# The second normalisation of the state in L3_attn: from VectorE to GpSimd, one slot sooner

**Profile.** One profiled execution on the slowest core, in us unless ns is written; L12 is line 12 of the kernel. 1 busy time (PEld: TensorE's weight loads), 2 busy tenths in 40 slices (PEclk: granted clock), 3 DMA queues, 4 the chain that ended last, 5 costly groups with the idle time before them and its releaser, 6 DMA issues. The chain is left out here.

```text
span 1711.5 us, 42342 instructions
## 1 busy us (share of the span) xinstructions
PE 1607.3 (94%) x14925; PEld 1210.5 (71%) x14925; DVE 1392.4 (81%) x4075; ACT 1237.8 (72%) x4825; POOL 777.9 (45%) x992
## 2 busy tenths in 40 slices
PE   8999999999989999789999999788899999999998
PEld 7886568999955556546667888556555677888877
DVE  6777887787899889888878787698899877777775
ACT  4557997666599999559993444386799767787775
POOL 2335882000166788357762111121677544445455
PEclk9999999999988799899999999889999999999999
DMA  9001000000000000000000000214000000111200
GB/s 303 1 2 40 2 2 2 2 2 2 2 2 2 2 2 2 1 1 2 2 2 2 2 2 2 95 56 191 2 2 2 2 2 14 50 50 51 68 21 26
DMA packets 16001, 43.28 MB, mean 25 GB/s; under 512 B 5680, under 2 KB 9008, under 8 KB 13872
## 3 DMA queue, kind: packets, MB, share of 16 engines
q1 hardware_dynamic: 15792, 40.58, 6.7%
HBM read 29.04 MB, written 11.53 MB: 24 GB/s over the span
## 5 line engine op out<-in xcount | busy, mean ns | idle before, releaser
L1894 POOL TENSOR_TENSOR a_probs<-a_probs,a_rinv 128x512 f32<-128x512 f32 (+1 forms) x288 | 272.4, 947 | 163.0 <-DVE a_rinv L1740 159.0
L1506 ACT ACTIVATE a_probs<-bank,a_negmax 128x128 f32<-128x128 f32 x896 | 326.4, 437 | 18.4 <-DVE a_negmax L1705 14.7
L1894 POOL TENSOR_TENSOR c_probs<-c_probs,c_rinv 128x512 f32<-128x512 f32 x192 | 200.2, 1043 | 187.3 <-DVE c_rinv L1740 184.1
L1506 ACT ACTIVATION_READ_ACCUMULATOR a_probs<-bank,a_negmax 128x1 f32 x896 | 240.8, 277 | 0.0
L1294 PEld LDWEIGHTS bank<-const,a_probs 128*128 128x128 f32 x1024 | 116.8, 145 | 115.0 <-issue 95.9
L1943 POOL TENSOR_TENSOR a_rstd<-a_ve,neg_half 128x1 f32<-128x1 f32 x128 | 70.6, 551 | 274.4 <-DVE a_ve L1793 273.2
L1294 PE MATMUL bank<-const,a_probs 128*128 128x128 f32 x1024 | 175.9, 291 | 2.2 <-DVE a_r L1771 1.0
L1709 DVE TENSOR_REDUCE a_negmax<-bank 128x4 f32<-128x512 f32 x192 | 130.1, 679 | 17.9 <-PE bank L1265 17.8
L1276 PE MATMUL bank<-state_t,w_L_ffn 128*128 128x128 f32 x1024 | 135.9, 276 | 0.0
L1747 DVE COPY a_probs_t<-bank 128x512 f32<-128x512 f32 (+1 forms) x192 | 118.4, 617 | 15.7 <-PE bank L1294 15.2
L1541 ACT ACTIVATE c_probs_t<-bank 128x512 f32<-128x512 f32 x176 | 105.4, 599 | 33.3 <-PE bank L1294 32.3
(11 more groups left out here) (304 smaller groups left out, 4328.5 us busy)
## 6 DMA issues: line engine op xcount, KB each, us to landing
space<-kept_halves SPq DMA_DIRECT2D x20, 512.0 KB, 4.4
kept_halves<-stage SPq DMA_DIRECT2D x6, 1024.0 KB, 4.6
w_L_ffn<-in_L_ffn SPq DMA_DIRECT2D x1, 3184.0 KB, 21.2
w_L_xattn<-in_L_xattn SPq DMA_DIRECT2D x1, 2050.0 KB, 8.9
kept_halves<-xq SPq DMA_DIRECT2D x2, 1024.0 KB, 4.1
kept_halves<-xqt SPq DMA_DIRECT2D x2, 1024.0 KB, 4.3
w_L_xattn<-in_L_xattn SPq DMA_DIRECT2D x1, 1536.0 KB, 8.2
ctx_t<-in_ctxT SPq DMA_DIRECT2D x1, 1024.0 KB, 11.5
```

The costliest lines, as they stand in the source:

```text
L1506: op = act.activation(p, bank_of("scores", n)[:, j * width:(j + 1) * width], ACT.Exp, scale=-1.0 if plan.masked_by_dve(s) else 1.0, bias=n ...
L1894: pool.tensor_tensor(p, p, along(rinv[:, n % PB, 0:heads], wide(kind) // heads), ALU.mult).then_inc(sems["norm_done"], 1)
```

**Starting point.**

- time, median of 3 runs: 1715.98 us (1712.54 to 1717.97)
- time of the profiled execution: 1713.31 us
- its span in the profile: 1711.5 us
- granted TensorE clock, mean: 0.975
- PE busy: 1607.3 us (94%)
- DVE busy: 1392.4 us (81%)
- ACT busy: 1237.8 us (72%)
- POOL busy: 777.9 us (45%)
- L1808 (second normalisation, all layers): 32 operations, from 1227.0 to 1683.4 us

**Reference program.**

```python
x = _layernorm(x + _L3_attn_ref(x, L3_attn_Wq, L3_attn_Wk, L3_attn_Wv, L3_attn_Wo), axis=-1)
x = _layernorm(x + _L3_xattn_ref(ctx_1024, x, mask_BxS2_bk0, L3_xattn_g1, ...), axis=-1)

def _L3_xattn_ref(x, latents, mask, g1, b1, g2, b2, Wq, Wkv, Wout):
    def layer_norm(x, g, b):
        mu = jnp.mean(x, axis=-1, keepdims=True)
        var = jnp.mean((x - mu) ** 2, axis=-1, keepdims=True)
        return (x - mu) * jax.lax.rsqrt(var + EPS) * g + b
    xn = layer_norm(x, g1, b1)
    ln_lat = layer_norm(latents, g2, b2)      # latents = the state
    ...
```

**Modification.** The second normalisation of the steps of L3_attn is issued on GpSimd, directly behind the reciprocal root that it reads, and is due five slots behind the last unit of its step, where it was due six. Its place in the steps of L3_xattn, and the slots of the transposition and of the copy, are as before.

```diff
@@ REST
-    "normalise_again": {"all": 6, "mqa": 5, "h8p": 7, "moe": 8, "h64m": 7, "ffn": 4},
+    "normalise_again": {"all": 6, "mqa": 5, "h8p": 7, "moe": 8, "h64m": 7, "ffn": 4, "h8r": 5},
@@ VectorE
-                            if what == "normalise_again":
+                            if what == "normalise_again" and plan.next_kind(s) != "h64m":
                                 normalise_again(s)
@@ GpSimd
                             if what == "stats":
                                 pool.wait_ge(sems["var_ready"], s + 1)
                                 pool.tensor_tensor(rstd[:, b:b + 1], ve[:, b:b + 1], neg_half[:, 0:1], ALU.pow).then_inc(sems["rstd_ready"], 1)
+                            if what == "normalise_again" and plan.next_kind(s) == "h64m":
+                                pool.wait_ge(sems["rstd2_ready"], 1 + sum(plan.affine_next(t) for t in range(s)))
+                                pool.tensor_scalar(LH[:, b % R_RING, :], X[:, b, :], mv2[:, b, 0:1], rstd2[:, b:b + 1], ALU.subtract, ALU.mult).then_inc(sems["norm2_ready"], 1)
                             if what == "normalise" and plan.affine_next(s):
```

**Effect.**

| | before | after |
|---|---|---|
| time, median of 12 runs each | 1713.99 us | 1709.56 us |
| range of the runs | 1711.86 to 1717.97 | 1705.46 to 1712.51 |
| time of the profiled execution | 1713.31 us | 1711.44 us |
| its span | 1711.5 us | 1709.7 us |
| first to twelfth transposition L1411 | 95.18 us | 91.76 us |

A forecast was written before the change was run, and what follows sets the result against it. The prediction expected ScalarE and TensorE to limit the L3_attn step near 7.85 us, plus 0.1 to 0.2 of coupling. 12 steps x 0.65 = 7.8 us, taken from 1715.98, gave 1708.3 us, range 1703 to 1714.5.

The forecast's parts named there:

- The operation is slow because it meets GpSimd's product: L3_attn's second normalisation on VectorE takes 1.18 us, starting 0.05 us before GpSimd's 1.04 us product; its line's median is 0.34.
- GpSimd does it in about 0.80 us and stays less full than the others: In L3_attn steps, the operation takes 0.80 us on GpSimd, raising it from 6.25 to about 7.05 us a step.
- It ends near 1297.0 instead of 1297.38, which alone gives 0.4 us: Second normalisation on GpSimd starts right after the reciprocal root, which ends at 1296.17, and finishes 0.4 us sooner.
- VectorE, no longer held, comes to the next residual sum sooner: In L3_attn, VectorE reaches its copy and next residual sum about 1.2 us sooner; the step gains 0.6 to 0.8 us.
- About 12 steps: About 12 of L3_attn's 16 steps show the wait, 12 x 0.65 = 7.8 us; the four overlapping L3_xattn count nothing.
- The other side: GpSimd, 7.05 us full, hands products to TensorE late in L3_attn, 0.8 us a step: about 1721 us; slower had chance 0.05.

**Why the kernel became faster, and by less than forecast.**

The main cause of the 4.5 us: before, the second normalisation of L3_attn ran on VectorE at the moment when GpSimd ran a product of 1.04 us, took 1.18 us instead of 0.35, and lay on the chain that set the step of 8.65 us: VectorE ran through the steady steps without waiting for anyone, and TensorE's transposition waited for this operation in each. The change takes the 1.18 us off that loop and puts 0.80 us of GpSimd on it, behind other GpSimd work: 8.34 us a step, 0.31 less, 3.42 us over the eleven steady steps. That GpSimd's operation lies on the new loop with its whole length was shown from both sides: with only half of its columns it took 0.21 us less and so did the step, and behind a product of 1.04 us in GpSimd's order the step took 1.01 us more. The time of an operation that neither meets the product nor waits shows what was to be had: with it on VectorE, one slot sooner and behind the row maximum, a step took 7.82 us and the kernel 9.6 us less than before (0.9944).

The prediction was 1708.3 us, a gain of 7.8 from the 1715.98 then known (exactly subtracted, 1708.2). The measured 1709.56 us lies 1.3 us from it, and that is luck in part: over twelve executions the kernel before took 1713.99 us, 2.0 less than in the three then known, and the gain was 4.5 us, little over half of the forecast. At 0.26% (0.18 to 0.35%) it also falls, by its middle value, into the outcome "within 0.3%", which had a chance of 0.23, and not into "faster by over 0.3%", which had 0.72. Point by point:

- *The operation is slow because it meets GpSimd's product.* Right. Placed on VectorE where no product runs, it took 0.35 us in all twelve cases, and the step fell by 0.83 us, the same as the 0.83 us that it had lost.
- *GpSimd does it in about 0.80 us and stays less full than the others.* Right in both: 0.80 us, and 6.98 us of 8.34.
- *It ends near 1297.0 instead of 1297.38, which alone gives 0.4 us.* Nearly right: the path from the end of VectorE's operation L1650 (the rotated queries and keys) to the transposition fell from 3.02 to 2.69 us, by 0.33.
- *VectorE, no longer held, comes to the next residual sum sooner, so the chain moves up too and the step falls to about 7.85 us plus 0.1 to 0.2 of coupling.* This is the step that failed. The loop did not run through VectorE's free stretch. It led from the transposition over TensorE's scores and value projection to VectorE, where the values are taken out of PSUM (L1618), and from L1650 over GpSimd's product for the keys (1.08 us), its reciprocal root and the operation back to the transposition; and VectorE spent most of what it had won as two waits of 0.4 us for TensorE. The only gain was the difference on the loop itself, 0.31 us a step and not 0.65. I read four engines' busy time as the floor of the step, where a loop of dependences through three of them was longer than any. The floor itself was right: the placement on VectorE behind the row maximum reached 7.82 us, by keeping the operation at 0.35 us.
- *About 12 steps.* Right: eleven steps gave 0.31 each, and TensorE's wait at the first transposition fell by 0.29 too.
- *The other side: GpSimd hands its products over late.* It did not happen with the change as made: the waits from 1229 to 1327 us list none of TensorE for a product of GpSimd. With the operation on GpSimd in the old slot, behind one product, something like it did: 9.35 us a step and 12.8 us over before, with TensorE waiting for the state and not for a product. So of the two halves the sooner slot is what makes the change a gain. Alone, on VectorE, it gave 0.9981 (0.9968 to 0.9994), the whole change 0.9974 (0.9965 to 0.9982), and these two intervals overlap, so the runs do not tell them apart.

The Trainium skill, page Perfetto Trace Analysis, section Optimizing Scalar/DVE Operations, says that VectorE and GpSimd share an SBUF port, so that moving work from one to the other might not help. The outcome of the move alone agrees, as in the old slot it cost 12.8 us, but the chain of that run names another reason than the port: the operation stood behind a product of 1.04 us in GpSimd's order.

What stays open: a transposition issued one slot later takes away TensorE's wait in both kernels, but it changes the order of use of two PSUM banks and so brings a wait for VectorE of its own. What it would give without that was not tried.

**What to carry to other kernels.**

When the wait that closes a loop ends with an operation that is several times slower than the same line elsewhere (1.18 against 0.34 us here), look first at what runs beside it: another place in the same engine's order was worth 0.83 us a step, another engine 0.31. Time freed on an engine that is 96% busy shortens the step only down to the longest loop of dependences that is then left (1.08 us of VectorE's time freed, 0.31 us gained), so follow the chain of waits through one whole period, and add up old and new pieces on it, before using busy times as the floor. An operation moved to GpSimd also takes on all that stands ahead of it in GpSimd's order.

**What the runs showed of the hardware.**

Which of two engines pays for a collision hung on about 0.1 us. In the kernel before, the second normalisation on VectorE starts 0.05 us ahead of GpSimd's product of 128x512; the product takes 1.04 us, as its other uses in this stage do, and the VectorE operation ends 0.09 us after it (1297.38 against 1297.29). This holds in all twelve steady steps, with 0.05 or 0.06 us between the starts. Later in the same trace the same line starts 0.16 us ahead of such a product, and is not slowed:

```profile
1342.42 0.32 DVE L1808 TENSOR_SCALAR wq<-state,c_mv,c_rstd 128x128 f32<-128x128 f32 x1
1342.58 1.05 POOL L1894 TENSOR_TENSOR c_probs<-c_probs,c_rinv 128x512 f32<-128x512 f32 x1 [0.87 <-DVE c_rinv L1740]
```

The first normalisation, L1798, a VectorE operation of the same shape, behaves alike: it takes 0.32 to 0.34 us wherever it starts 0.15 to 0.17 us ahead of a product, and 0.68 to 0.71 us in the four cases where it starts 0.41 to 0.45 us after one, each time ending 0.08 or 0.09 us behind it. The Trainium skill, page SBUF — State Buffer, section Who interferes with whom, says that a VectorE `tensor_scalar` can run in a mode that contends with GpSimd for one port pair, as an exclusive lock, and that whoever issues first gets it for the whole instruction while the other is blocked. The trace agrees where VectorE starts after the product, and where it leads by 0.15 us or more, as it is not slowed there; the product behind it hardly is either (1.05 or 1.06 us for L1894 against 1.04). For a lead of 0.05 us the trace does not agree, by the start times of the profile, and the measurement decides; whether the profile's start is the moment at which the port is taken, no run here shows. Nor does the slowed operation need its whole 0.35 us behind the product: it ends 0.09 us after it.

A product of VectorE with both inputs in SBUF (L1650, 128x256) was slowed too, but less: 0.65 us where it overlaps a GpSimd product, in the kernels before and after, and 0.43 us in the two kernels with the transposition issued one slot later, where it does not. In the kernel after it ends 0.27 us behind the end of the product at its side (1294.11 against 1293.84).

The length of the 128x128 operation on GpSimd is not in proportion to its columns: 0.80 us for 128 and 0.59 for 64, so by an estimate from these two, two operations of 64 columns would cost 1.17.

Over the twelve transpositions looked at, TensorE's granted clock fell in one kernel only, that with the operation on GpSimd in the old slot. These are two of its steps: start and end, length, then busy time (and count) of PE, PEld, DVE, ACT and POOL, the granted clock, DMA share and GB/s.

```profile
1287.45:1296.81 9.36, 7.78 (x73) 4.87 (x75) 7.27 (x21) 7.85 (x37) 7.05 (x9) 1.00 0.00 0
1296.81:1307.54 10.73, 9.38 (x72) 6.14 (x74) 7.08 (x21) 7.88 (x37) 7.04 (x9) 0.84 0.01 2
```

In the steps ahead of the first of them, TensorE had stood still for 1.52 us at each transposition, with a clock of 1.00. Then, in a step of the same work, the mean granted clock was 0.84, between the two levels of 1.2 and 2.4 GHz, and the step took 1.37 us more; it happened twice (10.73 and 10.75 us). The steps that waited 0.83 or 0.52 us, before and after, kept 1.00.
